# Attention scores from two fp32r parts, two heads at a time in 64-row halves, with one quantiser step moved from VectorE to GpSimd

**Profiler page.** The page is one execution under the profiler, slowest core; times in us unless marked ns, Lnnn a source line. Parts: engine busy times, 40 slices in busy tenths (PEclk is TensorE's granted clock), DMA queues, the critical chain, the costliest instruction groups (busy, mean ns, idle before and its releaser), DMA issues.

```text
span 242.1 us, 5787 instructions; the slowest of 8 cores (240.1 to 242.1 us)
## 1 busy us (share of the span) xinstructions
PE 224.8 (93%) x1965; PEld 189.6 (78%) x1965; DVE 195.0 (81%) x387; ACT 161.0 (67%) x319; POOL 176.8 (73%) x246
## 2 busy tenths in 40 slices
PE   4999999797999999999999999999998998999994
PEld 4899999576676779686886688777787987997974
DVE  0557968989999858889899878597898899687992
ACT  2628786656674857978939786999955563466640
POOL 8681999889989776796937454799977658678710
PEclk9999999979589999999999999999999999999999
DMA  6997084345011256004843012010041010201002
GB/s 151 279 275 245 18 230 132 91 131 156 6 45 43 59 159 164 7 0 113 259 134 110 3 58 67 4 58 21 25 120 35 5 41 5 87 0 37 0 0 89
DMA packets 16887, 20.95 MB, mean 87 GB/s; under 512 B 2588, under 2 KB 14812, under 8 KB 16860
## 3 DMA queue, kind: packets, MB, share of 16 engines
q1 hardware_dynamic: 16860, 20.60, 29.3%
HBM read 9.19 MB, written 3.32 MB: 52 GB/s over the span
## 4 chain that ended last, share of the span: by engine, by line
PE 38%; DVE 20%; POOL 11%; ACT 10%; DMA 8%; issue 8%; SPq 4%; DVEq 0%; ACTq 0%; POOLq 0%
PE psum L1338 6%; PE psum L1321 5%; PE psum L91 4%; DVE maxima L996 4%; PE psum L93 4%; PE psum L92 4%; PE psum L1420 4%; PE psum L1311 3%; DMA qst<-in_w_tok 3%; DMA region<-in_xT 3%; POOL h L636 3%; PE psum L1503 3%; DVE m_amax L919 3%; ACT probs L1225 2%; DVE region L1107 2%
## 5 line engine op out<-in xcount | busy, mean ns | idle before, releaser
L996 DVE TENSOR_REDUCE maxima<-psum 128x2 f32<-128x648 f32 (+2 forms) x56 | 46.0, 847 | 4.2 <-PE psum L1321 2.8
L1225 ACT ACTIVATE probs<-psum 128x648 f32<-128x648 f32 (+2 forms) x64 | 39.4, 659 | 11.5 <-PE psum L1338 10.9
L872 POOL TENSOR_SCALAR_AFFINE_SELECT probs<-probs 128x256 f32<-128x256 f32 (+2 forms) x64 | 31.6, 512 | 10.5 <-ACT probs L1225 10.4
L1321 PE MATMUL psum<-kst,qst 96*128 96x196 bf16 (+2 forms) x192 | 31.7, 265 | 3.3 <-DVE maxima L996 3.0
L91 PE MATMUL psum<-gate_up,rounded 128*128 128x512 f32 (+3 forms) x90 | 33.2, 369 | 0.9 <-DVE rounded L86 0.7
L93 PE MATMUL psum<-gate_up,rounded 128*128 128x512 f32 (+3 forms) x90 | 31.5, 349 | 0.0
L92 PE MATMUL psum<-gate_up,rounded 128*128 128x512 f32 (+3 forms) x90 | 31.4, 349 | 0.0
L1144 ACT ACTIVATE rounded<-psum 128x384 fp32r<-128x384 f32 (+2 forms) x49 | 21.2, 451 | 15.0 <-PE psum L1300 14.9
L1311 PE MATMUL psum<-mask_qk,identb 128*128 128x128 bf16 (+2 forms) x112 | 28.1, 261 | 1.5 <-DVE maxima L996 1.0
L91 PE MATMUL psum<-rounded 128*128 128x256 f32 (+2 forms) x82 | 25.7, 314 | 0.5 <-DVE rounded L82 0.5
L1338 PE MATMUL psum<-qst,kst 99*128 99x196 bf16 (+2 forms) x192 | 24.9, 256 | 0.9 <-ACT probs L1225 0.4
(11 more groups left out here) (143 smaller groups left out, 594.8 us busy)
## 6 DMA issues: line engine op xcount, KB each, us to landing
kst<-parts SPq DMA_DIRECT2D x24, 162.0 KB, 2.9
qst<-parts SPq DMA_DIRECT2D x24, 162.0 KB, 2.9
region<-in_xT SPq DMA_DIRECT2D x4, 588.0 KB, 7.4
region<-in_w_mlp SPq DMA_DIRECT2D x5, 256.0 KB, 3.2
region<-h_dram SPq DMA_DIRECT2D x7, 128.0 KB, 2.0
region<-xq_dram SPq DMA_DIRECT2D x7, 128.0 KB, 2.0
out_rows<-region SPq DMA_DIRECT2D x7, 128.0 KB, 1.7
qst<-in_w_tok SPq DMA_DIRECT2D x2, 384.0 KB, 6.9
```

Source lines behind the costliest of these rows:

```text
L872: pool.affine_select(out=at, in_=at, compare_op=ALU.is_ge, fill=0.0, base=0, pattern=[[0, nh], [1, rows]], channel_multiplier=-1).then_inc ...
L996: dve.tensor_reduce(maxima[half][0:rows, c, at:at + nh].rearrange("p (a h) -> p a h", a=2), src, AX.X, ALU.max).then_inc(max_done.sem, 1)
L1225: act.activation(dst, pair(step)[0:rows, 0:banks, 0:nh // banks * w], ACT.Exp, scale=SCALE).then_inc(exp_done.sem, 1)
L1321: ins = pe.matmul(to[0:rows, a, x * w:(x + 1) * w], qst[i % 2][0:ROWS, h, q0:w], kst[i % 2][0:ROWS, h, 0:w], start=x == 0 and not mask_fir ...
```

**Timings so far.**

| | before |
|---|---|
| time, median of 3 runs | 244.19 us |
| span of the profiled execution, slowest core | 242.1 us (cores 240.1 to 242.1) |
| TensorE matmul busy | 224.8 us, 93% |
| TensorE weight load busy | 189.6 us, 78% |
| VectorE busy | 195.0 us, 81% |
| GpSimd busy | 176.8 us, 73% |
| ScalarE busy | 161.0 us, 67% |
| chain that ended last | PE 38%, DVE 20%, POOL 11%, ACT 10%, DMA 8%, issue 8% |
| third part of q and k on GpSimd ("last") | 8 of 1504 ns |
| second part of q and k on ScalarE ("part 1") | 8 of 743 ns |
| issue of one transfer of the turned maxima on SyncE, in the chain | 0.74 us |

**Computes.**

```python
h = patches @ W.T + b                      # 196 tokens of 768 pixels, 256 wide
h = concatenate([h, txt], axis=1)          # + 128 text tokens: 324 tokens
q, k, v = layernorm(h) @ Wq + bq, ...      # 16 heads of 16
att = softmax(causal(q @ k.T / 4))
h = h + (att @ v) @ Wo + bo
# FFN: both operands of each product are quantised to FP4 in blocks of 16
h = h + fp4_linear(silu(fp4_linear(x, w_gate)) * fp4_linear(x, w_up), w_down)   # x = layernorm(h), 704 wide
```

**Change tried.**

- q and k are split into two fp32r parts instead of three bf16 parts. Three products of parts are stacked (48 rows a head), and two heads lie in one operand, one in partitions 0 to 63 and one in partitions 64 to 127. The two heads' matmuls follow each other, each on its own 64 rows and into its own bank. As many score matmuls as before; the mask product is cut into 64-row pieces, four a step instead of two.
- The steps "part 1" (ScalarE) and "last" (GpSimd) go, and the maxima are split into two parts instead of three. A stack is again 12 transfers an image, of 4-byte elements; the turned maxima go out in six transfers a half instead of three.
- The raw weights of the start lie in `probs` instead of `qst`.
- In the FFN the step q of tiles 0 to 8 goes from VectorE to GpSimd, directly behind the same tile's t. Tiles 9 and 10 are as before. The orders are otherwise the same.

```diff
-NPART = 3
-TERMS = 6
-Q_TERMS = [(0, 1, 2), (3, 4), (5,)]
-K_TERMS = [(0, 3, 5), (1, 4), (2,)]
+NPART = 2
+TERMS = 3
+Q_TERMS = [(0, 1), (2,)]
+K_TERMS = [(0, 2), (1,)]
 ROWS = TERMS * HD
-MINUS_ONES = -(1.0 + 2.0 ** -8 + 2.0 ** -9 - 2.0 ** -16)
+HALVES = 2
+STRIP = P // HALVES
+PAIRS = H // HALVES
 VW = 32
 VS = HD + 1
-STACK_DMAS = 12 * 16
-NEG_DMAS = NC * 16
+STACK_DMAS = 2 * TERMS * HALVES * 16
+NEG_DMAS = NC * NPART * 16
 EXP_PARTS = [(0, 0, 2), (0, 2, 2), (1, 0, 4), (2, 0, 4)]
...
-def prob_lo(kc, head):
-
-    return 4 * sum(queries_from(i) for i in range(kc)) + head * queries_from(kc)
+def prob_lo(kc, at):
+
+    return 4 * sum(queries_from(i) for i in range(kc)) + at * queries_from(kc)
+
+
+def place_of(kc, head):
+
+    nh = next(nh for c, _, nh in EXP_PARTS if c == kc)
+    return head // nh * nh + head % HALVES * (nh // HALVES) + head % nh // HALVES
...
@@ POOL_ORDER @@
-    ("x2 y", 2), ("m t", 2), ("exp", 3, 2, 2), ("exp", 3, 2, 1), ("exp", 3, 2, 0), ("exp", 3, 3, 1), ("x2 out", 2),
-    ("exp", 3, 3, 0), ("m out", 2), ("m y", 3), ("m y", 4), ("m t", 3), ("m out", 3), ("m t", 4), ("m out", 4),
-    ("x2 root", 3), ("m y", 5), ("x2 y", 3), ("m t", 5), ("m out", 5), ("x2 out", 3), ("m y", 6), ("m y", 7),
-    ("m t", 6), ("m out", 6), ("m t", 7), ("m y", 8), ("m out", 7), ("m t", 8), ("m y", 9, 0), ("m out", 8),
+    ("x2 y", 2), ("m t", 2), ("m q", 2), ("exp", 3, 2, 2), ("exp", 3, 2, 1), ("exp", 3, 2, 0), ("exp", 3, 3, 1), ("x2 out", 2),
+    ("exp", 3, 3, 0), ("m out", 2), ("m y", 3), ("m y", 4), ("m t", 3), ("m q", 3), ("m out", 3), ("m t", 4), ("m q", 4), ("m out", 4),
+    ("x2 root", 3), ("m y", 5), ("x2 y", 3), ("m t", 5), ("m q", 5), ("m out", 5), ("x2 out", 3), ("m y", 6), ("m y", 7),
+    ("m t", 6), ("m q", 6), ("m out", 6), ("m t", 7), ("m q", 7), ("m y", 8), ("m out", 7), ("m t", 8), ("m q", 8), ("m y", 9, 0), ("m out", 8),
...
-    mask_qk = sb("mask_qk", [P, P], BF16)
+    mask_qk = sb("mask_qk", [P, HALVES + 1, P], BF16)
...
-    parts = sb("parts", [P, NPART, 4, T], BF16)
-    qst = [sb(f"qst{i}", [P, H, T], BF16) for i in range(2)]
-    kst = [sb(f"kst{i}", [P, H, T], BF16) for i in range(2)]
+    qk_hi = sb("qk_hi", [P, 4, T], F32R)
+    qk_parts = qk_hi[:].bitcast(F32), qkf[:]
+    qst = [sb(f"qst{i}", [P, PAIRS, T], F32R) for i in range(2)]
+    kst = [sb(f"kst{i}", [P, PAIRS, T], F32R) for i in range(2)]
     vblk = [sb(f"vblk{i}", [P, NC, H * VS + VW - VS]) for i in range(2)]
     NM = H // 2 * NC
-    maxima, maxrest = ([sb(f"{a}{i}", [P, NC, H // 2]) for i in range(2)] for a in ("maxima", "maxrest"))
-    maxparts = [sb(f"maxparts{i}", [P, NC, NPART, H // 2], BF16) for i in range(2)]
-    negturned = [sb(f"negturned{i}", [NPART * NM, P], BF16) for i in range(2)]
+    maxima = [sb(f"maxima{i}", [P, NC, H // 2]) for i in range(2)]
+    maxparts = [sb(f"maxparts{i}", [P, NC, NPART, H // 2]) for i in range(2)]
+    negturned = [sb(f"negturned{i}", [NPART * NM, P]) for i in range(2)]
...
-    room = [s[:].rearrange("p h t -> p (h t)").bitcast(F32) for s in qst]
-    wtok = room[0][:, 0:KT * D].rearrange("p (k d) -> p k d", d=D)
-    wqk = room[0][:, KT * D:KT * D + KD * 4 * P].rearrange("p (k t c) -> p k t c", t=4, c=P)
-    wv = room[1][:, 0:KD * D].rearrange("p (k d) -> p k d", d=D)
-    wo = room[1][:, KD * D:2 * KD * D].rearrange("p (k d) -> p k d", d=D)
+    room = Carver(probs[:].rearrange("p g x -> p (g x)"))
+    wtok, wqk, wv, wo = room.take(KT, D), room.take(KD, 4, P), room.take(KD, D), room.take(KD, D)
...
+    def tile_q(eng, of, done):
+        t, at = of[0], part_of(of)
+        eng.wait_ge(*m_sum_done.by(*of))
+        eng.tensor_tensor(m_y[t % 2][:, at], m_addend[t % 2][:, at], m_sum[:, at], ALU.subtract).then_inc(done, 1)
...
             if i < 2:
-                sp.wait_ge(*split_done.by_all(over(range(len(raw)))))
-                sp.wait_ge(*first_split.by_all(over(range(len(PIXEL_HALVES)))))
+                sp.wait_ge(kst_made, len(kst))
             else:
                 sp.wait_ge(*exp_ready.by_all(over(i - 2, range(4), range(len(EXP_PARTS)))))
             if part == 0:
                 sp.wait_ge(*qk_done.by_all(over(i, (t, t + 1))))
-            elif part == 1:
-                sp.wait_ge(*part_1_done.by(i, t // 2))
             else:
-                sp.wait_ge(*last_done.by(i, t // 2))
+                sp.wait_ge(*rest_done.by(i, t // 2))
             for term in terms[part]:
-                sp.dma_start(rows[i % 2][term:term + ROWS - TERMS + 1:TERMS, :, :],
-                             parts[:, part, t:t + 2, :]).then_inc(stack_in[i], 16)
+                for a in range(HALVES):
+                    first = a * STRIP + term
+                    sp.dma_start(rows[i % 2][first:first + ROWS - TERMS + 1:TERMS, :, :].bitcast(F32),
+                                 qk_parts[part][:, t + a, :]).then_inc(stack_in[i], 16)
 
         def neg_out(i, half):
 
             sp.wait_ge(*neg_done.by(i, half))
             for c, (q0, q1) in enumerate(QUERIES):
-                of = slice(c * NPART * H // 2, (c + 1) * NPART * H // 2)
-                sp.dma_start(qst[i % 2][ROWS:ROWS + NPART, half * H // 2:(half + 1) * H // 2, q0:q1],
-                             negturned[half][of, 0:q1 - q0]).then_inc(negmax_in[i][half], 16)
+                for part in range(NPART):
+                    at = (c * NPART + part) * H // 2
+                    row = ROWS + part
+                    sp.dma_start(qst[i % 2][row:row + STRIP + 1:STRIP, half * PAIRS // 2:(half + 1) * PAIRS // 2,
+                                            q0:q1].bitcast(F32),
+                                 negturned[half][at:at + H // 2, 0:q1 - q0]).then_inc(negmax_in[i][half], 16)
...
-        pool.affine_select(out=mask_qk[:], in_=mask_qk[:], compare_op=ALU.is_ge, fill=MASKED, base=0,
-                           pattern=[[-1, P]], channel_multiplier=1).then_inc(made, 1)
+        pool.affine_select(out=mask_qk[:], in_=mask_qk[:], compare_op=ALU.is_gt, fill=0.0, base=-STRIP,
+                           pattern=[[STRIP, HALVES + 1], [-1, P]], channel_multiplier=1).then_inc(made, 1)
...
-            under = k[ROWS:P, :, :].rearrange("p h t -> p (h t)").bitcast(F32)
-            pool.memset(under, MINUS_ONES).then_inc(kst_made, 1)
+            pool.memset(k[:].rearrange("p h t -> p (h t)").bitcast(F32), -1.0).then_inc(kst_made, 1)
...
-                pool.tensor_tensor(qkf[:, t], qkf[:, t], parts[:, 0, t], ALU.subtract).then_inc(rest_done.sem, 1)
-            elif kind == "last":
-                i, x = of
-                t = slice(2 * x, 2 * x + 2)
-                pool.wait_ge(*part_1_done.by(i, x))
-                pool.tensor_tensor(parts[:, 2, t], qkf[:, t], parts[:, 1, t], ALU.subtract).then_inc(last_done.sem, 1)
+                pool.tensor_tensor(qkf[:, t].bitcast(F32R), qkf[:, t], qk_hi[:, t].bitcast(F32),
+                                   ALU.subtract).then_inc(rest_done.sem, 1)
             elif kind == "neg":
                 i, half = of
                 count = max_split.by(i, half)[1]
-                m, r, to = maxima[half][:], maxrest[half][:], maxparts[half]
+                m, to = maxima[half][:], maxparts[half]
                 pool.wait_ge(*max_done.by_all((i, *x) for x in maxima_of(half)))
                 if i:
                     pool.wait_ge(*neg_ready.by(i - 1, half))
-                pool.tensor_copy(to[:, :, 0, :], m).then_inc(max_part_done[0], 1)
-                pool.wait_ge(max_part_done[0], count)
-                pool.tensor_tensor(r, m, to[:, :, 0, :], ALU.subtract).then_inc(max_part_done[1], 1)
-                pool.wait_ge(max_part_done[1], count)
-                pool.tensor_copy(to[:, :, 1, :], r).then_inc(max_part_done[2], 1)
-                pool.wait_ge(max_part_done[2], count)
-                pool.tensor_tensor(to[:, :, 2, :], r, to[:, :, 1, :], ALU.subtract).then_inc(max_split.sem, 1)
+                pool.tensor_copy(to[:, :, 0, :].bitcast(F32R), m).then_inc(max_hi_done, 1)
+                pool.wait_ge(max_hi_done, count)
+                pool.tensor_tensor(to[:, :, 1, :].bitcast(F32R), m, to[:, :, 0, :],
+                                   ALU.subtract).then_inc(max_split.sem, 1)
...
-                dve.tensor_reduce(maxima[half][0:rows, c, at:at + nh].rearrange("p (a h) -> p a h", a=2), src, AX.X,
-                                  ALU.max).then_inc(max_done.sem, 1)
+                to = maxima[half][0:rows, c, :].rearrange("p (a x) -> p a x", a=HALVES)
+                dve.tensor_reduce(to[:, :, at // 2:(at + nh) // 2], src, AX.X, ALU.max).then_inc(max_done.sem, 1)
...
-                    act.wait_ge(*last_done.by_all(over(i - 1, range(2))))
+                    act.wait_ge(*rest_done.by_all(over(i - 1, range(2))))
                     act.wait_ge(stack_in[i - 1], STACK_DMAS)
                 act.wait_ge(*qk_ready.by(i, t))
                 act.activation(qkf[:, t, :], bank(step)[:, 0:T], ACT.Identity, bias=bqk[:, t:t + 1])
```

(131 more changed lines are left out.)

**After the run.** Change in run time: +12.0%.

The changed kernel takes 273.8 us (median of 4, 272.5 to 275.1) against 244.2 us before: 1.120 times as long, with a 95% interval of 1.116 to 1.125.

What follows compares the result with a forecast made beforehand. The prediction took TensorE to bound the kernel from 60 to 165 us, with VectorE close behind. From 244.2 us it took off 7 and added 2.5 for GpSimd's chain, giving 239.7 us, range 232.5 to 247.

Steps and rivals of the forecast that it cites:

- Scores and masks in pairs take half, 21 us less TensorE work: From 60 to 165 us, score and mask matmuls overlapping in pairs save 21 us of TensorE work, 7 us of it time.
- GpSimd's chain should give back about 2.5 us: In the FFN, q of nine tiles on GpSimd lengthens its chain and costs the kernel about 2.5 us.
- The slower case named in advance: Score matmuls: fp32r at 196 and 68 columns costs four cycles a column, eating pairing's gain; about 247 us; slower 0.23.
- Nothing net: Way from q and k to their stack: work freed on ScalarE and GpSimd offsets more transfers for the maxima, no change.

**Why the prediction was wrong.**

It said 239.7 us, 4.5 us faster: 7 us gained by pairing the scores and 2.5 us lost in the FFN. Measured were 273.8 us: 22.3 us lost by the scores and 7.9 us by the quantiser's step.

**The main cause is the TensorE clock, which the new scores let fall.** The prediction priced every matmul at the full clock and never asked what less work would do to it. In the kernel before, a core spends 0.5 to 10 us at 1.2 GHz; in the changed one 37 to 55 us, and the steps that start there fall 11 to 18 us behind. Adding TensorE work shows that the fall costs time of its own and doesn't merely go with the loss. With 12 us of useless pairs streamed in front of the max steps, the time at 1.2 GHz fell from between 34 and 51 us a core to between 10 and 24, and the kernel with the new scores alone went from 266.6 to 263.1 us instead of to 278. If the added work cost its full length, the clock paid for it and 3.5 us more, about 15 of the 22 us. That is an upper estimate, as some of the added work lay in TensorE's waits: by what the added pairs cost where the clock was full in both kernels, 2.5 to 9 us for two thirds of them, all of them cost nearer 9 us, and the clock then carries about 12. The steps that start at 1.2 GHz with the new scores alone fall 11 to 14 us behind, which agrees. Waits alone don't explain the fall: in streams without any gap the clock fell in fp32r pairs of 68 columns, in single products on 48 rows and in products of 68 columns on 96 rows, and stayed up in pairs of 324 columns. TensorE does wait longer in the changed kernel, though, and how much those waits add to the fall was not tried.

**"Scores and masks in pairs take half, 21 us less TensorE work": right for a stream, wrong for this kernel.** Streamed alone, a pair of 324 columns took 0.149 us, where two bf16 products took 0.278. Two things keep the kernel from getting that. First, each change between full-array products and products in halves costs about 90 ns or more, 232 and 240 ns against 139 and 149 in the streams. The Trainium skill, TensorEngine Tiling (Array Packing), section Tiling Modes, says that changing the tiling mode drains TensorE; the traces agree, with those 232 and 240 ns. The order of steps, in which scores alternate with projections, transposes and FFN products, changes layout 107 times instead of 32, with the attention products, four side by side, as a layout of their own. At the price of the streams 75 changes are 7 us at full clock. The kernel itself pays more on the way back: from the last score of 324 columns to the third full-array product it takes 0.66 us instead of 0.38. The kernel before with nothing but its masks cut in halves took about 249.4 instead of 243.8 us, which fits, though its clock fell too. Second, steps are short. An exp step is one or two pairs, and its pair of 324 columns holds TensorE for 0.26 to 0.34 us up to the next step's start, as long as the two products of before, 0.28. Clearly shorter are only the max steps of several heads: those of four heads and 196 columns went from 0.57 to 0.41 us, in the medians of all cores at full clock and without waits.

**"GpSimd's chain should give back about 2.5 us" was mis-sized by three.** With q alone on GpSimd the kernel took 252.2 us, 7.9 us more. The prediction took q at 1.56 us, like t; it took 1.86 us, and with 0.82 us on VectorE before, nine steps come to 9.4 us more chain. It then let most of that hide in GpSimd's idle time. It did not hide, because that idle time was mostly the wait for VectorE inside the same chain: of GpSimd's waits from 150 to 218 us, 7.5 us were for a tile's scale and 4.7 us for its q. Now t, q and out follow each other on one engine, and the next tile's y waits behind them. The 7 us taken off VectorE and the waits for q that went gave back no more than 1.5 us, the difference of 9.4 and 7.9.

**The slower case named in advance had the wrong mechanism.** It was that fp32r costs several cycles a column below 256 columns. In the stream 324, 196 and 68 columns took 151, 111 and 111 ns on 96 rows. There is a floor of 0.11 us, no price per column, and a pair shares it. At 68 columns the floor is as long as four cycles a column would be, at 196 it is far from it. The 247 us of that case were low since it had neither the clock nor the layout in it.

**"Nothing net" for the transfers did not hold, and its size is open.** The stack transfers take 4.4 to 5.9 us from issue to landing instead of 2.9, and six transfers instead of three bring the maxima. TensorE's waits that end with a landing sum to 5 to 8 us a core with the new scores alone, against under 1 us before, and in the chain of work that ended last SyncE's issuing went from 4% to 8% of a longer span. The first exp step of image 0 falls back by some 1 us more than its neighbours, that of image 1 by 0.8 to 2 us. No run took the transfers apart from the rest. The shares of the clock, the layout and the transfers in the 22.3 us overlap, since a wait or a change of layout also counts where the clock is down; they can't be added up.

**What to carry to other kernels.**

Packing products in halves of the array pays in long runs of such products; before counting on it, count how often the order changes between layouts, and gather the packed ones. On an engine whose clock follows its load, taking work away is not free: read the granted clock of the stretch, and test a loss with added useless work in the same layout. Moving a step of a serial chain to the engine that holds its neighbours puts its full length on the chain, however idle that engine looks.

**What was not expected of the hardware.**

- The clock fell in streams that had no gap: on one core 4.6 us into single fp32r products on 48 rows with 324 columns, and 4.7 us into pairs of 68 columns, with TensorE shown busy for 4.00 of 4.00 us before the first of these falls. It also fell in fp32r products of 68 columns on 96 rows. Busy time from the profile doesn't tell whether the clock will hold.
- Added work made a kernel faster: 56 useless pairs of 256 columns, 6 us at full clock, took 3.5 us off (266.6 to 263.1 us), while 56 full-array products of the same length added 5 us.
- fp32r with 196 and with 68 columns cost the same, 0.11 us, on 96 rows and as a pair in halves.
- A float32 subtraction of 128 x 704 on GpSimd took 1.86 us as q and the addition of the same size 1.56 us as t. Why they differ was not tried.
